# Two column-transform banks in each of eight blocks per image instead of one bank in each of sixteen

### Which function is being tuned?

```
x = x + irfft2(mix(rfft2(group_norm(x))))     # mix: complex channel mixing at 64 x 32 low modes
x = x + conv3x3(group_norm(x), kernels)       # padding 1, 64 -> 64 channels
```

### What was edited?

`t_bank_at(k)`, which named at most one bank for block k, becomes `t_banks_at(k)`, a list. Blocks 0 to 3 make two banks of the lower half each, and blocks 20 to 23 two banks of the next image's upper half each; blocks 4 to 7 and 24 to 27 make none. The banks, their order, their instructions and their waits stay; each engine does the two of a block one behind the other at the place where it did one. Two PSUM banks take turns for them, as before.

```diff
-        def t_bank_at(k):
+        def t_banks_at(k):
 
             b, kb = divmod(k, NB)
-            if kb < NHB:
-                return b, 1, kb
-            if T_LATER <= kb < T_LATER + NHB and b + 1 < B:
-                return b + 1, 0, kb - T_LATER
-            return None
+            if kb < NHB // 2:
+                return [(b, 1, 2 * kb), (b, 1, 2 * kb + 1)]
+            if T_LATER <= kb < T_LATER + NHB // 2 and b + 1 < B:
+                return [(b + 1, 0, 2 * (kb - T_LATER)), (b + 1, 0, 2 * (kb - T_LATER) + 1)]
+            return []
...
-                        if t_bank_at(k):
-                            t_bank(*t_bank_at(k))
+                        for bank in t_banks_at(k):
+                            t_bank(*bank)
...
-                if t_bank_at(k):
-                    t_high(*t_bank_at(k))
+                for bank in t_banks_at(k):
+                    t_high(*bank)
...
-                if t_bank_at(k):
-                    t_low(*t_bank_at(k))
+                for bank in t_banks_at(k):
+                    t_low(*bank)
```

### What does the profiler show before the change?

The page is one execution under the profiler, slowest core; times in us unless marked ns, Lnnn a source line. Parts: engine busy times, 40 slices in busy tenths (PEclk is TensorE's granted clock), DMA queues, the critical chain, the costliest instruction groups (busy, mean ns, idle before and its releaser), DMA issues.

```text
span 2872.2 us, 78866 instructions
## 1 busy us (share of the span) xinstructions
PE 2576.3 (90%) x32683; PEld 2204.6 (77%) x32683; DVE 2431.6 (85%) x3694; ACT 1651.9 (58%) x2171; POOL 1107.6 (39%) x903
## 2 busy tenths in 40 slices
PE   4899988444449999999999999999999999999999
PEld 1433334244448999999999999999999999999998
DVE  4777767433338999999999999999999999999998
ACT  3666677111135666756666675666667566666654
POOL 2333443111104444444444444444444444444444
PEclk9999999767869999999999999999999999999999
DMA  9999999999956566765766676575657657665664
GB/s 238 290 299 296 295 295 271 259 303 310 302 96 133 139 135 140 156 145 123 169 137 137 138 158 144 123 169 136 138 136 160 142 125 168 136 140 128 139 148 111
DMA packets 1138529, 517.84 MB, mean 180 GB/s; under 512 B 540053, under 2 KB 1129877, under 8 KB 1136149
## 3 DMA queue, kind: packets, MB, share of 16 engines
q1 hardware_dynamic: 1095092, 437.54, 65.3%
q10 hardware_dynamic: 36480, 50.33, 6.5%
q0 software_dynamic: 6624, 25.17, 2.7%
HBM read 361.99 MB, written 150.99 MB: 179 GB/s over the span
## 4 chain that ended last, share of the span: by engine, by line
issue 36%; POOL 26%; PE 8%; DVE 2%; POOLq 0%; DVEq 0%; ACT 0%; ACTq 0%
POOL b_vb L1226 16%; POOL b_m L1234 10%; PE ps L860 6%; PE ps L834 1%; PE ps L828 1%; DVE b_zl L1157 0%; PE ps L808 0%; POOLq L1224 0%; DVE b_vb L1152 0%; DVE b_ob L1176 0%; DVE b_ob L1171 0%; DVE b_th L1141 0%; DVE b_ob L1172 0%; DVE b_vb L1153 0%; DVE b_wl L1116 0%
## 5 line engine op out<-in xcount | busy, mean ns | idle before, releaser
L1226 POOL TENSOR_TENSOR b_vb<-b_yb 128x512 f32<-128x512 f32 x512 | 529.1, 1054 | 1104.7 <-ACT b_yb L968 1104.7
L1157 DVE SCALAR_TENSOR_TENSOR b_zl<-b_vb,b_sc,b_zh 128x1024 f16<-128x1024 f32 x512 | 655.5, 1314 | 23.8 <-ACT b_zh L978 20.5
L860 PE MATMUL ps<-b_wh,b_zh 128*128 128x192 f16 (+2 forms) x6080 | 622.8, 239 | 6.6 <-DVE b_zl L1157 5.8
L860 PE MATMUL ps<-b_wl,b_zh 128*128 128x192 f16 (+2 forms) x6080 | 619.0, 238 | 0.0
L860 PE MATMUL ps<-b_wh,b_zl 128*128 128x192 f16 (+2 forms) x6080 | 619.0, 238 | 0.0
L978 ACT ACTIVATE b_zh<-b_vb,b_sc 128x1024 f16<-128x1024 f32 x512 | 586.7, 1162 | 45.3 <-DVE b_vb L1153 28.2
L968 ACT ACTIVATE b_yb<-ps 128x512 f32<-128x512 f32 x512 | 306.1, 599 | 501.4 <-PE ps L834 495.3
L860 PEld LDWEIGHTS ps<-b_wh,b_zh 128*128 128x128 f16 x6080 | 493.1, 98 | 63.9 <-issue 18.8
L860 PEld LDWEIGHTS ps<-b_wl,b_zh 128*128 128x128 f16 x6080 | 495.5, 98 | 23.4
L860 PEld LDWEIGHTS ps<-b_wh,b_zl 128*128 128x128 f16 x6080 | 495.4, 98 | 23.4
L1176 DVE SCALAR_TENSOR_TENSOR b_ob<-ps,b_sc,b_ob 128x512 f32<-128x512 f32 x512 | 383.1, 748 | 27.0 <-DVE b_ob L1172 0.5
(11 more groups left out here) (150 smaller groups left out, 3083.9 us busy)
## 6 DMA issues: line engine op xcount, KB each, us to landing
room<-x SPq DMA_DIRECT2D x256, 512.0 KB, 7.2
b_xt<-x SPq DMA_DIRECT2D x256, 512.0 KB, 7.4
out<-b_ob SPq DMA_DIRECT2D x256, 512.0 KB
modes_x<-a_xc POOLq DMA_DIRECT2D x8, 1024.0 KB, 7.4
room<-L_conv_w_pos_r SPq DMA_DIRECT2D x2, 4096.0 KB, 33.7
room<-L_conv_w_pos_i ACTq DMA_DIRECT2D x2, 4096.0 KB, 38.5
m_w<-L_conv_w_pos_r SPq DMA_DIRECT2D x2, 4096.0 KB, 37.5
m_w<-L_conv_w_pos_i ACTq DMA_DIRECT2D x2, 4096.0 KB, 42.3
```

Of the source, the lines that this page charges most:

```text
L860: last = nc.tensor.matmul(ps[:, CV + i, (row + q0) * C:(row + q1) * C], z[:, pair % RING, part, :], w[:, part, q0:q1, :].rearrange("p q o ...
L1157: v.scalar_tensor_tensor(z_slot(zl, g), v_slot(g), of("rstd", g // NY), z_slot(zh, g), ALU.mult, ALU.subtract).then_inc(z_lo, 1)
L1226: nc.gpsimd.tensor_tensor(vb[:, g % 4, :, 0:2, :], cols[:, :, :, 0:PH], cols[:, :, :, 1:1 + PH], ALU.subtract)\
```

### How fast was the old version?

| what | value |
|---|---|
| time, median of 3 (lowest to highest) | 2875.8 us (2875.06 to 2875.96) |
| profiled execution: time; span | 2873.91 us; 2872.2 us |
| granted TensorE clock, mean over the span | 0.966 |
| TensorE matmul (PE) busy | 2576.3 us, 90% |
| VectorE (DVE) busy | 2431.6 us, 85% |
| ScalarE (ACT) busy | 1651.9 us, 58% |
| GpSimd (POOL) busy | 1107.6 us, 39% |
| waits of PE from 1000 to 2800 us: on DVE `b_zl` L1157 | 5.0 us in all, 7 times, longest 0.7 us |
| DVE `b_th` L1141 (`t_low`), two for each bank | 689 ns each |
| around an image's end, at 1626 us: PE starts a block's first y bank; DVE starts `take(k, 1)` | 1624.39 us; 1626.99 us |
| PE busy from 1535 to 1600 us; DVE busy there | 65.00 us; 63.38 us |

### Faster or slower?

New time over old: 1.0020, so close to no change.

| what | before | after |
|---|---|---|
| median time beside each other, 13 runs each | 2874.84 us (2872.68 to 2876.68) | 2880.99 us (2878.93 to 2882.39) |
| ratio | | 1.0020, 95% interval 1.0013 to 1.0028 |
| profiled execution: span | 2872.2 us | 2877.9 us |
| granted TensorE clock | 0.966 | 0.965 |
| busy: TensorE, VectorE, ScalarE | 2576.3, 2431.6, 1651.9 us | 2567.3, 2423.9, 1654.4 us |

The account below looks back on a forecast made before the run. TensorE was taken to bound phase B, VectorE close behind. Pairs saving 6 us against VectorE's waits left 0.4 us more per image, some 3 us over eight, less 1 us absorbed: 2877.5 us, within 2871 to 2885.

Parts of the forecast that it names:

- Which end pays: Behind an image's end, VectorE already 2.6 us behind the y bank: TensorE follows its pace, 1 us per image more than before.
- What the second bank costs TensorE: In a double block on TensorE: 1.06 us, block 9.39 us; saves 0.10 us a bank, 6 us over 15 halves.
- How fast VectorE falls behind: In a double block, VectorE takes about 9.6 us against TensorE's 9.39, so it loses 0.2 us per double block.
- When TensorE feels it: At product 1, after some 0.8 us of delay; in blocks 20 to 23 lag about 0.9 us, waiting 0 to 0.2 us.
- The net: Over the kernel: 0.4 us more per image, some 3 us over eight, less 1 us; 2877.5 us expected.
- what ordinary blocks absorb: In phase B's ordinary blocks: 1 us taken off the some 3 us of loss over eight images.
- The most likely outcome named: Whole kernel: time within 0.2% of before, chance 0.61, against faster 0.17 and slower 0.22.
- The way to slower that was named: Lag at product 1 moves sums, ScalarE rounding, next y copy: double blocks 9.8 us or more, about 2888 us; slower 0.22.

### Why the range held the time, and where the sum was off

- **Main cause.** The kernel took 6.15 us more because TensorE's waits for VectorE rose by some 22 us (by the block lengths), while the 60 pairs of banks saved it 17 us. What is left over comes from the rows of double blocks behind an image's end: each such half image lost 0.78 us, the halves in blocks 20 to 27 came out even. In a double block (one with two banks) TensorE has 9.21 us of work and VectorE 9.67 us, so VectorE falls behind by 0.46 us, and its four subtractions (2.81 us in one stretch) stand ahead of the take, by which VectorE empties product 1's PSUM bank and for which the next block's product 1 waits. TensorE's weight loads waited for that take 7 times in phase B, the loop over the blocks, before (2.0 us) and 58 times after (22.6 us). With the pairs in every other block, the same work, the kernel took 2859.8 us instead of 2881.0 us; with the take moved ahead of the subtractions 2862.7 us; with 1.05 us of subtraction left out of each pair (from the second image on) 2856.9 us. The same move of the take, in the kernel without pairs, gave 2874.4 us against 2875.8 us, a ratio of 0.9997 (0.9987 to 1.0006).
- **Which end pays.** Right, and shown: the prediction put the cost behind an image's end, where VectorE starts the take 2.6 us behind the y bank, TensorE's first work in a block. With the lower half's pairs alone (blocks 0 to 3) the kernel took 2879.9 us against 2874.7 us, with the upper half's alone (blocks 20 to 23) 2874.9 us. The first image, which has no image's end ahead of it, had the same pairs and got 0.4 us shorter in blocks 0 to 7; the prediction counted it with the others.
- **What the second bank costs TensorE.** This is the first term that was mis-sized. The prediction took 1.06 us for it, the whole stretch of a lone bank up to the next product, and so a saving of 0.10 us a pair. It costs 0.87 us and the pair saves 0.29 us. The idle time of 0.16 us behind a bank is part of the 1.06 us and comes once per pair: 57 times instead of 117. Over 15 half images the saving is 17 us, not 6 us. It could be seen before: 1.06 less 0.16 us is 0.90 us.
- **How fast VectorE falls behind.** Its double block was put at 9.6 us and is 9.67 us: right. But against TensorE's real 9.21 us instead of 9.39 us it loses 0.46 us a block, not 0.2 us. The same 0.18 us that made the saving larger made the lag larger.
- **When TensorE feels it.** The rule was right, the lag was not. The prediction let the take start 0.96 us behind the next block's y bank and grow late by 0.8 us more before TensorE waits. The traces agree: the take starts some 0.7 to 0.95 us behind in the steady state, and the wait begins at a lag of about 1.7 us. But after the changed blocks 20, 21 and 22 it starts 1.50, 1.98 and 2.18 us behind, where the prediction let the lag grow by about 0.9 us over all four. Blocks 21, 22 and 23 last 9.21, then 9.47 and 9.66 us, and block 24 waits too: 1.16 us in all where the prediction had 0 to 0.2 us, which takes the whole saving of that half.
- **The net.** Behind an image's end the waits rise by 2.05 us less the 0.15 us that was there before, some 1.9 us, where 1 us was forecast. With 1.16 us saved, the half loses 0.8 us; seven of them, less the 0.4 us of the first image, make 5 us. The prediction had 3 us over the eight images and took 1 us off for what ordinary blocks absorb. That last step failed: block 4 is an ordinary block and waits 0.45 us itself, as the lag of block 3 reaches it. The saving was forecast at 6 us and is 17 us, the waits at some 8 us and are 22 us: two errors of the same origin that nearly cancelled in the net. So that the time, 2881.0 us, came out only 3.5 us over the forecast of 2877.5 us and inside the range is in part luck. The most likely outcome named was a change within 0.2%; the ratio, 1.0020 (1.0013 to 1.0028), stands at that edge, and the runs do not tell on which side it lies.
- **The way to slower that was named** (ScalarE's rounding and the next y copy move too, a double block of 9.8 us or more in every place, 2888 us) did not come: 9.82 and 9.90 us are reached only in blocks 0 and 1 behind an image's end, where block 0 has the 0.61 us that it had before; farther on in a row of pairs the block is VectorE's 9.67 us, and the first ones of blocks 20 to 23 last 9.21 us. ScalarE's second copies cost TensorE nothing, since with VectorE's work cut and ScalarE's kept the double blocks last 9.21 us.

The Trainium skill, in "PSUM — Partial Sum Buffer", section "Engine vs sequencer instructions", states that VectorE's queue is strictly first in, first out. The traces agree: behind an image's end in the changed kernel, the take did not pass the 2.81 us of subtractions ahead of it, though its product had long been there (product 1 of block 1 ends by 1388.87 us, the subtractions start at 1392.79 us and the take at 1395.64 us).

### What carries over to other kernels?

Putting two pieces of side work into one step saves what each entry into it costs, but it also doubles what every other engine must do within that step: compare all engines' times for the doubled step, not for the mean. A slightly slower helper is harmless until its lag has used up the slack of the one wait that binds it, so place doubled steps with an ordinary one between them, and in an in-order queue place work that nobody waits for soon behind the instruction that somebody does. Size the cost of a second piece from its own instructions, without the idle time around the first. And look whether the first of a series of like stages enters with the same lag as the others before multiplying by their number.

### What did the runs show of the hardware that was not expected?

At a granted clock of 1.00, a lone bank of 32 f32 matmuls into 32-column tiles costs TensorE 1.16 us of block length, 8.33 against 7.17 us, and the second directly behind it 0.87 us, 27 ns for each matmul; so entering and leaving such a stretch costs 0.29 us. The timeline after shows it in two parts: the last six-matmul group of f16 ahead of the stretch takes 0.53 us (1534.82 to 1535.35) where it takes 0.45 us ahead of the y bank (1530.29 to 1530.74), and the weight loads stand idle 0.16 us behind it. The two make 0.24 of the 0.29 us. The y bank is f32 as well and has neither, so the change of type alone is not the cause; that it is the narrow tiles was not tried by itself. The Trainium skill, in "TensorEngine Tiling (Array Packing)", section "Key Properties", says that changing the tiling mode drains TensorE, and gives no time for it. By that rule two banks in one stretch drain once where they drained twice, and the trace agrees in the count: 57 idle times of 0.16 us instead of 117. That each of them is such a drain is not shown.
